# Rows of a mixture's tiles loaded six tiles ahead, and one stream's last answers placed behind the other's last tail

**Trace summary.** How to read it: one execution, slowest core, us unless ns; L and a number is a source line. 1 busy time by engine, 2 the same in 40 slices (tenths; PEclk the granted TensorE clock), 3 DMA queues, 4 the chain that set the end, 5 groups by cost and what they waited for, 6 DMA issues and landing times. The chain is left out here.

```text
span 3579.8 us, 63915 instructions
## 1 busy us (share of the span) xinstructions
PE 2848.6 (80%) x24218; PEld 2090.0 (58%) x24306; DVE 1973.4 (55%) x6642; ACT 1448.0 (40%) x3218; POOL 635.3 (18%) x853
## 2 busy tenths in 40 slices
PE   5888877766677898988988989989989979879353
PEld 2444656644564774765756756747657647658252
DVE  2566334367534347656666657666666576554312
ACT  1343333333464664434434434434334334347210
POOL 1122012133211011111111112111121111100303
PEclk8898989977897999999999999999999999989686
DMA  6301545500463620000000000000000000024253
GB/s 244 109 23 52 167 118 175 144 24 26 130 199 101 189 66 7 2 9 7 3 9 7 3 9 7 3 10 6 5 12 3 7 5 3 4 72 130 81 157 97
DMA packets 146512, 217.08 MB, mean 61 GB/s; under 512 B 20377, under 2 KB 99233, under 8 KB 146081
## 3 DMA queue, kind: packets, MB, share of 16 engines
q1 hardware_dynamic: 133920, 187.80, 17.3%
q0 software_dynamic: 12288, 25.19, 2.4%
HBM read 159.83 MB, written 53.08 MB: 59 GB/s over the span
## 5 line engine op out<-in xcount | busy, mean ns | idle before, releaser
L1120 ACT ACTIVATE ex<-bank 128x512 f32<-128x512 f32 x896 | 483.7, 601 | 630.7 <-PE bank L447 439.7
L1584 DVE TENSOR_REDUCE mx<-bank 128x4 bf16<-128x512 f32 x640 | 408.4, 684 | 103.8 <-PE bank L426 57.0
L933 POOL TENSOR_TENSOR rstd<-vare,power 128x2 f32<-128x2 f32 x192 | 135.7, 707 | 1438.8 <-DVE vare L1377 1438.8
L530 PE MATMUL bank<-qm,expert 128*128 128x128 f32 x1872 | 269.4, 291 | 2.3 <-ACT ex L1120 1.4
L999 POOL TENSOR_TENSOR oT<-oT 128x128 f32<-128x128 f32 x256 | 118.7, 464 | 843.9 <-DVE oT L1700 843.9
L942 POOL DMA_INDIRECT sent<-tail_tok,pos x192 | 191.3, 997 | 418.1 <-DVE pos L1512 374.4
L602 PE MATMUL bank<-ev,ex 128*128 128x65 f32 x2048 | 265.3, 272 | 0.0
L602 PEld LDWEIGHTS bank<-ev,ex 128*128 128x128 f32 x2048 | 256.4, 192 | 7.9 <-DVE mx L1584 2.1
L530 PEld LDWEIGHTS bank<-qm,expert 128*128 128x128 f32 x1872 | 248.3, 206 | 6.2 <-issue 6.0
L375 PE MATMUL bank<-hT,wproj 128*128 128x256 f32 x736 | 227.8, 404 | 16.7 <-ACT hT L1083 8.3
L420 PE MATMUL bank<-km,qb 32*128 32x512 bf16 x640 | 133.9, 426 | 133.6 <-DVE mx L1584 39.2
(11 more groups left out here) (208 smaller groups left out, 5223.2 us busy)
## 6 DMA issues: line engine op xcount, KB each, us to landing
expert<-in_moe SPq DMA_DIRECT2D x78, 578.0 KB, 3.9
expert<-in_moe SPq DMA_DIRECT2D x78, 512.0 KB, 3.9
expert<-in_moe SPq DMA_DIRECT2D x78, 384.0 KB, 3.2
sent<-zeros SPq DMA_DIRECT2D x8, 2560.0 KB, 9.1
qm<-sent SPq DMA_DIRECT2D x234, 64.0 KB, 3.5
answered<-qm SPq DMA_DIRECT2D x234, 64.0 KB
ctxT<-ctx_kept SPq DMA_DIRECT2D x32, 128.0 KB, 2.1
wproj<-in_wproj SPq DMA_DIRECT2D x1, 3328.0 KB
```

The costliest lines, as they stand in the source:

```text
L530: mm = nc.tensor.matmul(ps[:, chunk(c)], expert[s][:, t % SLOTS, chunk(c)], t_turned[s][:, t % 2, :], start=True, stop=True)
L1120: give(nc.scalar.activation(ex[s][:, i], ps[:].rearrange("p (i q) -> p i q", i=4), ACT.Exp, scale=SCALE), *key)
L1584: give(nc.vector.tensor_reduce(mx[s][:, b, HB * i:HB * i + HB], ps[:].rearrange("p (i k) -> p i k", i=HB), AX.X, ALU.max), *k, "s", b, i)
```

**Old kernel.**

| what | before |
|---|---|
| median of 3 runs | 3586.08 us (3584.69 to 3589.03) |
| profiled execution, its time and its span | 3581.99 us, 3579.8 us |
| PE busy over the span | 2848.6 us (80%) |
| PE busy, granted clock, 2800 to 3100 us | 265.68 us, 0.98 |
| PE busy, granted clock, 3300 to 3400 us | 38.01 us, 0.71 |
| PE busy, granted clock, 3400 to 3500 us | 59.46 us, 0.85 |
| PE idle before the row turns (L522), whole span, ended by the row load | 187.9 us |
| row load (64 KB), issue to landing, median | 3.5 us |
| weight load of 384 KB, issue to landing, median | 3.2 us |
| one answer fetch on GpSimd, with the issue before it, at 3382 us | 0.30 + 0.95 us |

**Computes.**

```python
logits = x @ gate.T; top_v, top_i = top_k(logits, 2)      # 8 experts, 2 for each token
out = 0
for e in range(8):
    layer 0:  y = relu(x @ w1[e].T) @ w2[e].T             # 128 -> 512 -> 128
    layer 1:  y = gelu(x @ W1[e].T + b1[e]) @ W2[e].T + b2[e]
    layer 3:  y = (silu(x @ gating[e]) * (x @ up[e])) @ down[e]   # 128 -> 256 -> 128
    out = out + weight(e) * y
```

**Modification.** Rows are loaded six tiles ahead into eight slots; they move to a half of the attention's `ex` buffer, and the answers, now in four slots, take the rows' old place. Weights are still loaded two tiles ahead into four slots. The store of an answer is now issued before the row load of its step, and the second part of the plan is read before the first tile. In the cost model, the first stream's "last" steps become ready 32 us after its last mixture ends and come 6 us apart instead of 3.

```diff
+ROW_SLOTS = 8
+ROWS_AHEAD = 6
+OUT_SLOTS = 4
+LAST_WAIT = 32.0
...
-        t_rows = [qm[s][:, 0:2, :].rearrange("p a (i f) -> p (a i) f", f=P) for s in range(STREAMS)]
+        t_rows = [ex[s][:, 2:4].rearrange("p u i f -> p (u i) f") for s in range(STREAMS)]
...
-        t_out = [qm[s][:, 3, :].rearrange("p (i f) -> p i f", f=P) for s in range(STREAMS)]
+        t_out = [qm[s][:, 0:2, :].rearrange("p a (i f) -> p (a i) f", f=P) for s in range(STREAMS)]
...
-                        yield "tile", 1.05 + 0.24 * n_hid, 0.3
+
+                        done = layer == 3 and n == TILES + 1
+                        yield "tile", 1.05 + 0.24 * n_hid, LAST_WAIT if done and s == 0 else 0.3
...
-                    yield "last", 0.0, 3.0
+                    yield "last", 0.0, 6.0
...
-                    for t in range(2):
+                    read_plan(BATCH)
+                    for t in range(ROWS_AHEAD):
                         load_rows(t)
...
                         if n + 2 < TILES:
-                            if (n + 2) % BATCH == 0:
-                                read_plan(n + 2)
                             load_expert(n + 2)
-                            load_rows(n + 2)
                         if n >= 2:
                             store_rows(n - 2)
+                        if n + ROWS_AHEAD < TILES:
+                            if (n + ROWS_AHEAD) % BATCH == 0:
+                                read_plan(n + ROWS_AHEAD)
+                            load_rows(n + ROWS_AHEAD)
```

More of the change, by code:

```diff
@@ L95 @@
     + [f"{n}{i}" for n in ("filled", "taken") for i in range(8)] \
-    + [f"{n}{s}_{i}" for n in ("rows_in", "expert_in", "last_in") for s in range(STREAMS) for i in range(SLOTS)] \
-    + [f"rows_out{s}_{i}" for s in range(STREAMS) for i in range(2)] \
+    + [f"{n}{s}_{i}" for n in ("expert_in", "last_in") for s in range(STREAMS) for i in range(SLOTS)] \
+    + [f"rows_in{s}_{i}" for s in range(STREAMS) for i in range(ROW_SLOTS)] \
+    + [f"rows_out{s}_{i}" for s in range(STREAMS) for i in range(OUT_SLOTS)] \
     + ["weights_in", "ffn_weights_in", "consts_set", "bias_made", "bias_in", "dve_step"]
@@ L518, in turn_rows @@
                     def turn_rows(t):
-                        i = f"rows_in{s}_{t % SLOTS}"
+                        i = f"rows_in{s}_{t % ROW_SLOTS}"
                         pe.wait_ge(sem[i], w.next(i, 16))
                         ps = open_bank("g", *k, "tT", t)
-                        filled(nc.tensor.transpose(ps[:, 0:P], t_rows[s][:, t % SLOTS, :], ident[:]), *k, "tT", t)
+                        filled(nc.tensor.transpose(ps[:, 0:P], t_rows[s][:, t % ROW_SLOTS, :], ident[:]), *k, "tT", t)
                     def first(t):
@@ L837, in load_rows @@
                     def load_rows(t):
-                        sp.dma_start(t_rows[s][:, t % SLOTS, :], sent[s][bass.ds(at[t][0], P), :])\
-                            .then_inc(sem[f"rows_in{s}_{t % SLOTS}"], 16)
+                        sp.dma_start(t_rows[s][:, t % ROW_SLOTS, :], sent[s][bass.ds(at[t][0], P), :])\
+                            .then_inc(sem[f"rows_in{s}_{t % ROW_SLOTS}"], 16)
                     def store_rows(t):
-                        sp.dma_start(answered[s][chunk(t), :], t_out[s][:, t % 2, :])\
-                            .then_inc(sem[f"rows_out{s}_{t % 2}"], 16)
+                        sp.dma_start(answered[s][chunk(t), :], t_out[s][:, t % OUT_SLOTS, :])\
+                            .then_inc(sem[f"rows_out{s}_{t % OUT_SLOTS}"], 16)
                     at = {}
@@ L981, in end @@
                         yield "tile"
-                    for i in range(2):
-                        rows_of = (TILES + 1 - i) // 2
+                    for i in range(OUT_SLOTS):
+                        rows_of = (TILES + OUT_SLOTS - 1 - i) // OUT_SLOTS
                         pool.wait_ge(sem[f"rows_out{s}_{i}"], w.next(f"rows_out{s}_{i}", 16 * rows_of))
@@ L1357, in stream @@
                 h, hh = h_tok[s], hh_tok[s]
-                gated_before, sent_before, stores = 0, 0, [0, 0]
+                gated_before, sent_before, stores = 0, 0, [0] * OUT_SLOTS
                 def rows_of(i):
@@ L1661, in mixture @@
                             ps = take(*k, "y", t)
[L1662 to L1666, removed]
+                            i = f"rows_out{s}_{t % OUT_SLOTS}"
+                            if w.new(i, stores[t % OUT_SLOTS]):
+                                dve.wait_ge(sem[i], stores[t % OUT_SLOTS])
+                            stores[t % OUT_SLOTS] += 16
+                            to = t_out[s][:, t % OUT_SLOTS, :]
                             if layer == 1:
```

**After the run.** Change in run time: -5.6%.

The changed kernel took 3386.33 us (median of 4 runs, 3383.48 to 3390.07) beside 3587.56 us for the kernel before in the same comparison (4 runs): a ratio of 0.9442, 95% interval 0.9421 to 0.9464. That is 201 us less, where 120 us had been forecast. A stage is bounded by starts of the row turns in the two traces (L522 before, L528 after); the share of the forecast that belongs to it stands beside each.

A forecast was written before the change was run, and what follows sets the result against it. TensorE, running one program in order, was taken to wait for row loads two tiles ahead. Savings of 45 + 50 + 8 + 25 - 8 = 120 us gave 3466 us, range 3430 to 3515 us.

The forecast's parts named there:

- the mechanism of the lead: Mixture tiles: rows six tiles ahead remove the loop of answer, row load and landing, 6.6 us for two tiles.
- the row wait beside a second stream: First 1400 us: of 89.5 us TensorE waits for rows, 50 us counted as saved.
- the gap before the last mixture: Before the last mixture: first stream's fetches moved behind the second stream's tail, saving 25 us.
- the rest slack: First 1400 us: another stream shares the engines, so part of the 89.5 us wait beyond 50 us saves nothing.
- The first stream's last mixture: Of the other 14 us of row wait, outside the first 1400 us and the gap, 8 us counted as saved.
- the tail's own work: Gap before the last mixture: the tail's scatter and plan stay, taken as 15 us of 41.3 us.
- two waits of 19.1 and 22.2 us: Gap: TensorE waits 19.1 us for the last tail's rows and 22.2 us for the first row load.
- the last mixture's row waits: Last mixture, one stream left: TensorE waits 62.3 us of some 130 us for rows over 39 tiles.
- 45 us were forecast for the lead: Last mixture: 3.3 us a tile falls to 2.1 us over 39 tiles, about 45 us saved.
- combines and stores among the tiles: Last mixture: the first stream's late answers among its tiles give back about 8 us.
- the weights' loop: Last mixture: weights two tiles ahead set the next pace, 1.9 us a tile, 2.1 us with contention.
- The danger that was named: Weights take over every wait, late answers hold SyncE and VectorE between tiles: about 3595 us; slower given 0.03.

**Why the prediction was wrong: the row wait paid in full, and more.**

The direction was right, and so was the mechanism of the lead. The kernel was expected to save 120 us (3466 us, range 3430 to 3515) and saved 201 us (3386 us); two terms of the sum were sized too small, the row wait beside a second stream (50 us for 101) and the gap before the last mixture (25 us for 41).

**The main cause.** TensorE stood for 89.5 us in the first 1400 us until the loads of the tiles' rows landed, because they were issued only two tiles ahead. The prediction counted 50 us of it as gain and called the rest slack, since a second stream works beside the mixture. This is the step that failed: there was next to no slack. With the rows six tiles ahead the wait is gone and the last turn of the fourth mixture starts 101 us earlier (1184.2 us instead of 1285.1 us). TensorE's idle time there fell by 79 us, so only some 10 us of the wait came back as other waits, and its busy time fell by 22 us besides. TensorE's order is one for both streams, so a turn that waits holds back the other stream's matmuls as well, and TensorE is the busiest engine there (709 of 946 us). The first stream's last mixture shows the same: of its 13.9 us of row wait 8 us were counted, and the stage that ends with it became 14.8 us shorter. With the last answers put back to their old place and all else of the change kept, the fourth mixture's last turn started at 1181.0 us and the kernel took 3418.76 us. With all of the change except the lead it took 3521.98 us, so the lead from two tiles to six carries some 130 us of the 201 us (each time beside its own runs of the kernel before, 3591.16 and 3587.56 us), and of the 101 us in the first four mixtures 77 us.

**Time went with the wait.** From the kernels' traces, one execution each, the row wait in the first 1400 us and the start of the last turn of the fourth mixture:

| kernel | row wait, us | last turn, us |
|---|---|---|
| before | 89.5 | 1285.1 |
| only the placement of the last answers changed | 86.0 | 1283.0 |
| whole change, but rows two tiles ahead | 73.6 | 1261.7 |
| whole change, but rows three tiles ahead | 13.1 | 1193.4 |
| whole change, rows six tiles ahead | 0 | 1184.2 |

Between two and three tiles the wait falls by 60.5 us and the time by 68.3 us, more than one for one; from three to six it is 13.1 us and 9.2 us. The 22 us of busy time came with the same instructions, and the granted clock of the stretch was 0.89 of full speed before and after. By lines of the kernel, 13 us of it lie in the tiles' own matmuls (the row turns went from 49.1 to 44.5 us, the first and second weights from 338.7 to 330.3 us); all other lines together changed by about 1 us. So it is the work beside the wait that became shorter. Lines are counted with their overlaps, which leaves 8 us between the two counts, and why those matmuls are shorter was not settled.

**The gap before the last mixture.** The prediction counted 25 us for moving the first stream's 32 fetches behind the second stream's tail, by taking 15 us for the tail's own work from two waits of 19.1 and 22.2 us. The gap went from 71.3 to 30.2 us, 41 us. The two waits became 3.1 and 12.4 us, which is 26 us, close to the forecast. A third one, of 15.0 us at the third row turn, went whole. The prediction had it in its count of the last mixture's row waits (62.3 us, of which 47.4 us come after that turn), as if the lead were its cause.

The fetches also held the tail in another way than the prediction gave. It read all 32 as standing ahead of the tail on GpSimd; in the trace before 12 run ahead of the tail's scatter and 20 behind it. What stood was VectorE, at combines of the first stream whose answers had not come, 7.97 and 7.35 us before it could do the tail's rows, and then SyncE, at output stores that waited for such combines (55.1 us in eight waits, 3331 to 3404 us) while the weights and rows of the last mixture were still to be issued. From three views of the kernel before, VectorE's timeline, SyncE's waits, and the chain that ends the 15.0 us:

```profile
3346.10 1.26 DVE L1441 SCALAR_TENSOR_TENSOR x_tok<-hid,slot_wts,x_tok 128x128 f32<-128x128 f32 x4 [7.97 <-DMA hid<-answered,answer]
3356.18 1.26 DVE L1441 SCALAR_TENSOR_TENSOR x_tok<-hid,slot_wts,x_tok 128x128 f32<-128x128 f32 x4 [7.35 <-DMA hid<-answered,answer]
...
SPq L907 <- DVE x_tok L1441: 55.1, 8, 13.8
...
3395.01 2.58 DMA hid<-answered,answer
...
3398.60 0.36 DVE x_tok L1441
...
3398.97 0.37 SPq L907
...
3399.53 0.36 SPq L834
...
3400.07 2.91 DMA qm<-sent
...
3403.03 0.48 PE bank L522
```

In the changed kernel SyncE waits for the tail's plan there (13.9 us) and not for a store. The two halves of the change overlap at the 15.0 us: the placement alone takes the gap from 71.3 to 29.5 us (the kernel took 3544.31 us, 47 us below its kernel before), the rows six ahead without the placement take it to 56.8 us, since six row loads are already issued when SyncE comes to that store.

**The last mixture came out right, by errors that cancel.** 45 us were forecast for the lead and 8 us taken off for combines and stores among the tiles; 38.5 us were measured for both. The loss of 8 us does not exist: with only the placement changed, the mixture took 123.0 us between the same turns instead of 122.8 us. And the lead gave less: a tile went from 3.41 us (122.8 us in the 36 tiles between those turns) to 2.34 us (84.3 us), where 3.3 and 2.1 us over 39 tiles had been counted. The 2.1 us came from the weights' loop (its 5.5 us over three tiles are 1.83 us, not the 1.9 us that the prediction wrote) with a landing of 3.2 us. In this stretch the median landing of the 384 KB weights rose to 4.3 us, while the DMA share went from 0.51 to 0.85, and TensorE waits 24.1 us for them, since they are still loaded two tiles ahead. No run loads them further ahead.

The Trainium skill's page "DMA: Bandwidth & Descriptors" (Anatomy of one DMA) puts a fixed 2 us on a transfer on GpSimd's path, most of it the receipt of the write. The rows' loads here are issued by SyncE, the shortest took 1.9 us for 64 KB before the change, and no run separates the two parts or tries a smaller tile.

**The danger that was named** was that the weights take over every wait and the late answers cost more than the gap gave, 3595 us. The weights took over 24 us in the last mixture and 3.0 us in the first four, where their two tiles of lead suffice; the answers cost nothing that can be seen.

**What the lead does not carry.** With the rows at two tiles and all the rest of the change kept, the kernel took 3521.98 us, some 22 us less than the 3544.31 us with only the placement changed. The chain of the kernel before shows a plan read of 0.52 us and 0.17 us behind it in front of the loads at every fourth tile; the change moves that read out of the way. How the 22 us are shared between this and the four answer slots stays open.

**What to carry to other kernels.**

Where one engine works through a single order for two streams, a wait in one stream is not slack merely because the other stream has work: here, on the busiest engine, nearly all of it was time. Write the loop of a ring out with all that its issuer does before the load (stores, plan reads), divide it by the lead, and do the same for the next ring: three tiles of lead left 28.5 us of row wait where a stream was alone, six left none, and then the weights' ring set the pace. Work that only has to be done by the end, such as last answers, belongs behind what another stream waits for on any engine: here the fetches on GpSimd held up VectorE, VectorE's combines held up SyncE, and TensorE stood at the end of that chain.

**What the runs showed of the hardware.**

The granted clock of the last mixture rose from 0.86 to 0.99 when its waits shrank (PE busy 78 of 127 us before, 64 of 89 us after), and 14 of its 38 us came as shorter busy time; no run tells how much of the 14 us is the clock's. Loads took longer to land where more were moved at a time: in the last mixture, at 244 GB/s and a DMA share of 0.85 instead of 147 GB/s and 0.51, the median of the 384 KB loads rose from 3.2 to 4.3 us and that of the 64 KB row loads from 3.0 to 3.8 us. A read of eight plan words into SyncE's registers takes 0.52 us. The Trainium skill's page "DMA: Bandwidth & Descriptors" (Latency and other measured facts) gives a floor of about 600 ns for such a load. The trace is a little below it, at 520 ns for the shortest of 60.
